# A token sum in eight pieces, filler matmuls around the start and the end, and a reordered tail that ScalarE shares

### What is the reference?

```python
# x: (8, 1024, 256), 16 heads of 16
qkv = _layernorm(x) @ Wqkv                   # q, k, v; q_rot, k_rot = rotated q, k
num = exp(q_rot @ k_rot.T * scale)
den = sum(exp(q @ k.T * scale), axis=-1)     # unrotated, and not masked
y = where(causal, num / den, 0) @ v
x = x + y @ Wout + bout

xf = _layernorm(x).reshape(-1, 256)
out_shared = square(relu(xf @ Ws1)) @ Ws2    # the shared expert
logits = xf @ Wr                             # 8 experts
rw = softmax(top_k(logits, 2)); prob = trunc(onehot @ rw)   # 0 unless a weight is 1
out_routed = sum over e of prob[e] * (square(relu(xf @ W1[e])) @ W2[e])
x = x + out_shared + out_routed
```

### Which lines change?

GpSimd's sum of the input and the bias, one instruction over 8 token blocks, becomes eight instructions, one for each block, of which the last signals. TensorE gets matmuls of the identity with itself, into a PSUM tile whose content isn't used: 22 at the start, 3 behind each tile of transposes, 30 and 22 between the first projection and the first scores, and 9, 3 and 4 in the tail. The tail's tiles stand in another order. ScalarE copies t2 tiles 0 and 1 and does Relu and Square of all four up tiles; VectorE reads the rest in an order of its own. The logits are computed with the tokens as rows, 128 tokens by 8 experts at a time, instead of transposed ones that are then transposed back. Head of the tail's list and changed parts:

```diff
+END_TILES = [("norm", 0), ("acc", 2), ("acc", 3), ("t2", 2), ("t2", 3), ("norm", 1), ("acc", 0), ("acc", 1), ("up", 2),
+             ("up", 3), ("logits", 1), ("down", 2), ("down", 3), ("t2", 0), ("t2", 1), ("logits", 0), ("up", 0), ("up", 1),
+             ("down", 0), ("routed", 0), ("down", 1)]
+END_READ = [("norm", 0), ("acc", 2), ("acc", 3), ("t2", 2), ("t2", 3), ("norm", 1), ("acc", 0), ("acc", 1), ("logits", 1),
+            ("down", 2), ("down", 3), ("logits", 0), ("down", 0), ("routed", 0), ("down", 1)]
+END_COPIED = [("up", 2), ("up", 3), ("t2", 0), ("t2", 1), ("up", 0), ("up", 1)]
+END_BUSY = {("norm", 1): 9, ("acc", 0): 3, ("t2", 0): 4}
+WARM_UP = (22, 3, 3, 30, 22)
...
-                            nc.gpsimd.tensor_tensor(x_acc[:, :, :], x_in[:, :, :],
-                                                    bias[:, :].unsqueeze(1).to_broadcast([P, NB, D]), ALU.add
-                                                    ).then_inc(x_copied, 1)
+                            for i in range(NB):
+                                last_copy = nc.gpsimd.tensor_tensor(x_acc[:, i, :], x_in[:, i, :], bias[:, :], ALU.add)
+                            last_copy.then_inc(x_copied, 1)
...
-            exp_gap(B - 1)
+            for tile in END_COPIED:
+                n, (what, t) = END_TILES.index(tile), tile
+                if tile == ("up", 1):
+                    exp_gap(B - 1)
+                act.wait_ge(end_full, n + 1)
+                if what == "t2":
+                    nc.scalar.activation(xn2t[:, :, 2 * t * P:(2 * t + 2) * P], bank(n).rearrange("p (k n) -> p k n", k=KC),
+                                         ACT.Copy).then_inc(end_copied, 1)
+                else:
+                    h = hidden2[:, t % 2, :]
+                    nc.scalar.activation(h, bank(n)[:, 0:2 * P], ACT.Relu).then_inc(end_copied, 1)
+                    act.drain()
+                    nc.scalar.activation(h, h, ACT.Square).then_inc(hidden_ready, 1)
...
+            def keep_busy(count):
+                for _ in range(count):
+                    nc.tensor.matmul(side[:, 0:P], ident[:, :], ident[:, :], start=True, stop=True)
+
             pe.wait_ge(consts, 5)
+            keep_busy(WARM_UP[0])
...
                 elif what == "logits":
-                    pe.wait_ge(end_taken, END_TILES.index(("logits_t", t)) + 1)
-                    for i in range(2):
-                        mm = nc.tensor.transpose(side[:, i * P:(i + 1) * P], logits_t[:, i * P:(i + 1) * P], ident[:, :])
+                    for i in range(NB // 2):
+                        if i % 2 == 0:
+                            end_read(("t2", 2 * t + i // 2))
+                        for k in range(KC):
+                            mm = nc.tensor.matmul(side[:, i * E:(i + 1) * E], xn2t[:, k, (4 * t + i) * P:(4 * t + i + 1) * P],
+                                                  wr_sb[:, k, 0:E], start=k == 0, stop=k == KC - 1)
...
             for t in range(4):
                 xt_tile(0, t, bank(t))
+                keep_busy(WARM_UP[1] if t < 3 else WARM_UP[2])
...
             pe.wait_ge(more_loaded, 16 * MORE_LOADS)
+            keep_busy(WARM_UP[3])
             pe.wait_ge(raw_ready, 2)
             pe.wait_ge(taken["qk"], 2)
+            pe.wait_ge(first_sent[1], 16)
+            keep_busy(WARM_UP[4])
             batch(0, True, False)
...
             for n in range(IN_LOOP, len(END_TILES)):
-                pe.wait_ge(end_taken, n - 2 * RING + 1)
+                if END_TILES[n] in END_BUSY:
+                    end_read(END_TILES[IN_LOOP - 1])
+                    keep_busy(END_BUSY[END_TILES[n]])
+                if n >= 2 * RING:
+                    end_read(END_TILES[n - 2 * RING])
                 end_tile(n, bank(n))
```

More of the change, by code:

```diff
@@ L276, in block @@
         end_taken = sem("end_taken")
+        end_copied = sem("end_copied")
         raw_of = [raw[:, :], y_sb[:, 0, 0:HALF]]
@@ L748, in experts, with end_read @@
                     pe.sem_inc(full["gen"], TILES["gen"])
+            def end_read(tile):
+                if tile in END_COPIED:
+                    pe.wait_ge(end_copied, END_COPIED.index(tile) + 1)
+                else:
+                    pe.wait_ge(end_taken, END_READ.index(tile) + 1)
             def end_tile(n, side):
@@ L758, in end_tile @@
                 elif what == "acc":
-                    pe.wait_ge(end_taken, END_TILES.index(("norm", 1 - t // 2)) + 1)
+                    end_read(("norm", 1 - t // 2))
                     for i in range(2):
@@ L768, in end_tile @@
                                                      xn[:, t % 2, i, k * P:(k + 1) * P], ident[:, :])
[L769 to L776, removed]
-                elif what == "logits":
-                    pe.wait_ge(end_taken, END_TILES.index(("logits_t", t)) + 1)
-                    for i in range(2):
-                        mm = nc.tensor.transpose(side[:, i * P:(i + 1) * P], logits_t[:, i * P:(i + 1) * P], ident[:, :])
+                elif what == "logits":
+                    for i in range(NB // 2):
[4 more added lines that the diff above has]
+                                                  wr_sb[:, k, 0:E], start=k == 0, stop=k == KC - 1)
                 elif what == "up":
-                    pe.wait_ge(end_taken, END_TILES.index(("t2", t)) + 1)
+                    end_read(("t2", t))
                     for k in range(KC):
@@ L1096, in ffn_tile, with end_tile @@
                     dve.drain().then_inc(out_ready, 1)
-            def end_tile(n, side):
-                what, t = END_TILES[n]
+            def end_tile(tile, side):
+                what, t = tile
                 b = B - 1
@@ L1103, in end_tile @@
                     spread_reciprocals((t,))
-                if what == "routed":
+                if tile == ("down", 0):
                     route(b)
-                dve.wait_ge(end_full, n + 1)
+                dve.wait_ge(end_full, END_TILES.index(tile) + 1)
                 if what == "norm":
@@ L1124, in end_tile @@
                                           ).then_inc(end_taken, 1)
-                elif what == "logits_t":
-                    nc.vector.tensor_copy(logits_t[0:P // 2, :], side[0:P // 2, 0:2 * P]).then_inc(end_taken, 1)
                 elif what == "logits":
                     half = slice(t * NB // 2, (t + 1) * NB // 2)
-                    nc.vector.tensor_copy(logits[:, half, :].rearrange("p (j i) e -> p i j e", i=2),
-                                          side[:, 0:2 * P].rearrange("p (i j e) -> p i j e", i=2, j=4)[:, :, 0:2, 0:E]
+                    nc.vector.tensor_copy(logits[:, half, :].rearrange("p i e -> p (i e)"), side[:, 0:E * NB // 2]
                                           ).then_inc(end_taken, 1)
@@ L1137, in end_tile @@
                         nc.vector.tensor_tensor(gap[:, :], top[:, :, 1], top[:, :, 0], ALU.subtract).then_inc(gap_ready, 1)
[L1138 to L1142, removed]
                 elif what == "down":
@@ L1220, in batch @@
                         if kind == "end":
-                            end_tile(t, side)
+                            end_tile(END_READ[t], side)
                         elif kind == "v":
@@ L1291, in _ @@
             low_reciprocals(last_b, G - 1)
-            for n in range(IN_LOOP, len(END_TILES)):
-                end_tile(n, bank(n))
+            for tile in END_READ[IN_LOOP:]:
+                end_tile(tile, bank(END_TILES.index(tile)))
             experts(last_b)
```

### Where does the old version spend its time?

One profiled execution on the slowest core, in us unless ns is written; L12 is line 12 of the kernel. 1 busy time (PEld: TensorE's weight loads), 2 busy tenths in 40 slices (PEclk: granted clock), 3 DMA queues, 4 the chain that ended last, 5 costly groups with the idle time before them and its releaser, 6 DMA issues.

```text
span 1654.7 us, 25505 instructions
## 1 busy us (share of the span) xinstructions
PE 1483.4 (90%) x8226; PEld 572.7 (35%) x8226; DVE 851.1 (51%) x1961; ACT 1587.1 (96%) x2641; POOL 521.9 (32%) x863
## 2 busy tenths in 40 slices
PE   4888989999999989999899899989999999999986
PEld 2322333333333333333343343333333333333334
DVE  5334434765346653566445653566434665356416
ACT  2999999999999999999999999999999999999992
POOL 3324133432234322333332323334133432234310
PEclk8998999999999999999999999999999999999998
DMA  5532233331434313333234234333243421433300
GB/s 160 156 99 80 86 106 115 120 101 55 131 115 131 111 44 122 122 124 106 80 118 124 94 96 131 100 121 97 73 131 115 141 93 42 135 113 103 115 27 26
DMA packets 95389, 172.05 MB, mean 104 GB/s; under 512 B 15696, under 2 KB 82256, under 8 KB 83152
## 3 DMA queue, kind: packets, MB, share of 16 engines
q1 hardware_dynamic: 94656, 169.55, 32.7%
q10 hardware_dynamic: 592, 0.79, 0.2%
HBM read 111.55 MB, written 58.72 MB: 103 GB/s over the span
## 4 chain that ended last, share of the span: by engine, by line
ACT 88%; PE 6%; issue 4%; DVE 1%; DMA 1%; DVEq 0%; ACTq 0%; POOL 0%; SPq 0%; POOLq 0%
ACT scores L541 57%; ACT probs L551 27%; ACT probs L553 4%; PE scores L599 2%; PE y_ps L628 1%; PE side L638 1%; PE scores L606 1%; PE scores L657 0%; DMA x_in<-in_L_attn_x 0%; PE side L657 0%; PE scores L647 0%; PE scores L773 0%; ACTq L315 0%; PE scores L784 0%; DVEq L894 0%
## 5 line engine op out<-in xcount | busy, mean ns | idle before, releaser
L541 ACT ACTIVATE scores<-scores 128x1024 f32<-128x1024 f32 x1024 | 1067.6, 1122 | 16.8 <-PE scores L599 16.5
L599 PE MATMUL scores<-stack 96*128 96x512 bf16 x2048 | 585.3, 385 | 77.8 <-ACT scores L541 40.1
L551 ACT ACTIVATE probs<-scores 128x1024 f32<-128x1024 f32 x512 | 491.7, 1111 | 2.8 <-PE scores L606 1.7
L606 PE MATMUL scores<-stack 96*128 96x512 bf16 (+3 forms) x1536 | 335.0, 330 | 46.7 <-ACT scores L541 37.6
L438 POOL TENSOR_SCALAR_AFFINE_SELECT probs<-probs 128x256 f32<-128x256 f32 (+1 forms) x640 | 240.8, 403 | 387.7 <-ACT probs L551 219.0
L628 PE MATMUL y_ps<-probs,v_sb 128*32 128x512 f32 (+3 forms) x3072 | 331.8, 504 | 5.1 <-POOL probs L438 5.1
L599 PEld LDWEIGHTS scores<-stack 96*128 96x128 bf16 x2048 | 152.6, 97 | 486.1 <-ACT scores L541 209.9
L541 ACT ACTIVATION_READ_ACCUMULATOR scores<-scores 128x1 f32 x1024 | 300.5, 293 | 0.0
L448 POOL TENSOR_TENSOR parts<-rest,parts 128x512 bf16<-128x512 f32 x124 | 143.2, 1155 | 292.8 <-DVE parts L961 292.8
L606 PEld LDWEIGHTS scores<-stack 96*128 96x128 bf16 x1536 | 116.9, 98 | 300.1 <-ACT scores L541 154.5
L446 POOL TENSOR_TENSOR rot<-raw,cos_sb 128x512 f32<-128x512 f32 x62 | 89.3, 1440 | 390.2 <-DVEq L971 390.2
(11 more groups left out here) (141 smaller groups left out, 1062.0 us busy)
## 6 DMA issues: line engine op xcount, KB each, us to landing
stack<-qk_parts SPq DMA_DIRECT2D x756, 128.0 KB, 2.6
qk_parts<-parts SPq DMA_DIRECT2D x127, 384.0 KB, 2.6
out<-x_mid SPq DMA_DIRECT2D x32, 256.0 KB, 2.9
x_in<-in_L_attn_x SPq DMA_DIRECT2D x7, 1024.0 KB, 5.3
stack<-qk_parts SPq DMA_DIRECT2D x18, 64.0 KB, 2.3
x_in<-in_L_attn_x SPq DMA_DIRECT2D x2, 512.0 KB, 4.4
probs<-in_L_attn_Wqkv SPq DMA_DIRECT2D x1, 512.0 KB, 5.7
cos_sb<-in_cos SPq DMA_DIRECT2D x1, 512.0 KB, 6.5
```

The costliest lines, as they stand in the source:

```text
L541: nc.scalar.activation(src, src, ACT.Exp, scale=SCALE, accum_out=den[:, g % 2, i, j:j + 1]).then_inc(exp_done, 1)
L551: nc.scalar.activation(probs[:, chunk % 2, j, :], src, ACT.Exp, scale=SCALE).then_inc(exp_done, 1)
L599: mm = nc.tensor.matmul(tile[:, half * HALF:(half + 1) * HALF], q[:, j, i * P:(i + 1) * P], k[:, j, half * HALF:(half + 1) * HALF], start= ...
L606: mm = nc.tensor.matmul(tile[:, col:col + n], k[:, h, i * P:(i + 1) * P], q[:, h, q0:q0 + n], start=True, stop=True)
```

### How long did it take before?

| | |
|---|---|
| median of three runs | 1656.29 us (1655.34 to 1660.13) |
| profiled execution | 1656.43 us, span 1654.7 us |
| ScalarE busy | 1587.1 us (96%) |
| TensorE matmul busy | 1483.4 us (90%) |
| VectorE busy | 851.1 us (51%) |
| GpSimd busy | 521.9 us (32%) |
| last scores exponential ends, row sum included | 1625.34 us |

### What was predicted before the run?

The prediction took ScalarE's exponentials to bound the loop and most of the gain to lie in the two ends: 1656.3 - 0.5 (pieces) - 3.5 (head) - 5.4 (tail) = 1646.9 us, given as 1647.0 us, range 1642.5 to 1651.0 us.

### Did it help?

New time over old: 0.9982, so close to no change.

The changed kernel took 1653.24 us (median of 20 runs, 1650.41 to 1655.51) and the kernel before 1655.91 us (20 runs, 1652.32 to 1660.13). The ratio is 0.9982 with a 95% interval of 0.9976 to 0.9988, so it is about 3 us (0.18%) faster, and not the 9 us that were forecast. The profiled execution took 1653.4 us, with a span of 1651.7 us.

What follows compares the result with a forecast made beforehand.

Steps and rivals of the forecast that it cites:

- The loop is bound by ScalarE: Loop: ScalarE's exponentials set its time; its listed waits for TensorE's scores are about 4 us from 80 to 1620 us.
- the sum in eight pieces is worth 0.5 us: Loop: GpSimd's input sum, holding it 4.53 us in each of eight batches, was split; estimated gain 0.5 us.
- The head brings 3.5 us: Before the steady exponentials: fillers end the projection 2 us earlier, and full-clock first scores gain about 1.5 us more.
- The tail brings 5.4 us: After the last exponential: earlier low-token accumulation and less VectorE work bring the last sum from 1650.82 to about 1645.4 us.
- The last stretch: End of the tail: copies and activations on ScalarE relieve VectorE, part of the tail's 5.4 us.
- The prediction's strongest way to a slower kernel: Head and tail: low-clock fillers, about 0.48 us each, delay real work 5 and 3 us; 1657 us; slower by over 0.3%: 0.02.

### Why was the prediction wrong: the tail paid, the head did not?

**The main cause of the 3 us is the tail.** With the fillers of the head taken out of the changed kernel, its time was 1651.19 us against 1655.64 us for the kernel before (ratio 0.9975), and with the sum in one piece as well, which leaves the tail alone, 1650.68 us against 1655.78 us (0.9956). The head's fillers alone gave 1656.26 us against 1655.78 us (1.0001).

**The loop is bound by ScalarE, and the sum in eight pieces is worth 0.5 us.** The first half held: ScalarE waited for TensorE's scores for 3.6 us between 80 and 1620 us before and for 3.8 us after. The 0.5 us didn't come: alone in the kernel before the pieces gave a ratio of 1.0003, and the changed kernel with the sum in one instruction took 1653.04 us.

**The head brings 3.5 us.** This step failed. The forecast took the 5.81 us of the first projection, and the low clock at the first scores, as fixed properties of the kernel, and took a lead at the third exponential for a lead at the end. Of that lead 0.1 us was left at the end of the last exponential.
- Without any filler the projection took 5.81 us and 5.30 us in two profiled executions with the old tail, and 3.67 us in two with the new one, so its slow pace wasn't a cost that only fillers remove. In the kernel before it shows in the weight loads, 0.34 us each at first and 0.19 us later; the granted clock of the profile reads 1.00 all along there. The Trainium skill, page "TensorE: Matmul & The Clock Gate", section "What's actually happening", says that the monitor behind the clock doesn't start with the kernel, so that the point of the rise differs between runs. The four traces agree that the time of the same eight instructions differs; they don't show that it differs by chance, as the two slow ones have one tail and the two fast ones the other.
- The 22 fillers at the start ran until the first transposes began, at 12.93 us instead of 12.37 us. The projection started at 17.63 us instead of 17.03 us; from the first transposes to it 4.7 us passed in both kernels, so the three fillers behind each tile of transposes took nothing.
- The first scores started at 33.68 us, where 32.5 us had been forecast (34.50 us before). With the full clock behind them the third exponential was 2.7 us ahead. But TensorE then waited for VectorE's copy of the next projection, at 38.38 us, which itself waited for the DMA that sends the rotated parts. The seventh exponential was 1.7 us ahead, and at 42.03 us it was no earlier than in the changed kernel without the head's fillers (41.93 us).
- Near 94 us a stretch at 1.2 GHz fell on a projection tile, and 1.4 us of the lead went there; 0.3 us were left at the 60th exponential and 0.1 us at the last. In the profiled execution of the kernel before with the head's fillers alone that stretch didn't fall there and 1.9 us were left, yet its median is that of the kernel before.

**The tail brings 5.4 us.** The forecast was right as far as VectorE's first sum on the accumulated tile of the low tokens. The accumulation of the output projection for the low tokens came 3.3 us earlier and was done in 1.12 us instead of 1.81 us, so that this sum came 4.0 us earlier, where 3.8 us had been forecast. From the last exponential's row sum to VectorE's last sum it took 26.2 us before and 22.0 us after, which is 4.1 us. Two terms were mis-sized.
- The last stretch: copies and activations on ScalarE were to bring another 1.6 us. In this execution 0.2 us came of it, as TensorE ran the last stretch at 1.2 GHz and two up tiles took 3.76 us, where 1.97 us were measured for them at the full clock. With less of it at the low clock, in the changed kernel without head fillers, the whole tail took 20.4 us, 5.8 us below the kernel before and close to the forecast. Two other executions of this tail, one of them with the head's fillers, had 20.4 us too.
- The end: the forecast ended at the last sum. The last store took 3.9 us to land where it had taken 2.2 us, and the span ended 4.4 us behind the last sum instead of 3.2 us.

The new order, the work moved to ScalarE and the direct logits were only run together, so how they share the tail's gain is not shown. The tail's fillers have no part in it that could be measured.

**The prediction's strongest way to a slower kernel was that the fillers would run at the low clock and stand in front of real work, 1657 us.** It didn't come to that. The 22 ahead of the first scores were done 0.77 us before the stacked data came, and ran at the full clock. What fillers did in the tail was to move the low clock: without them the accumulations took 3.75 us instead of 1.97 us, the up tiles 1.97 us instead of 3.76 us, and the ratio was 0.9982 with and without.

In the profiled execution the sum is 0.1 us (head and loop) + 4.1 us (tail) - 1.2 us (behind the last sum) = 3.0 us, the difference of the spans of 1654.7 us and 1651.7 us.

**What stays open** is why the tail gained less with the head's fillers than without them. Against the kernel before, the medians are 2.7 us lower with both, and 3.0 us with the sum in one instruction; without the head's fillers they are 4.5 us and 5.1 us lower (the last on five runs). Both pairs point to a cost of about 2 us, yet the head's fillers alone in the kernel before cost 0.5 us by the medians, with a ratio of 1.0001 (0.9992 to 1.0010). Low-clock stretches that meet the projection tiles more often would be one way: the stretch near 94 us was in four of the five profiled executions with head fillers and in one of the four without. But the loop, from the seventh exponential to the last row sum, took 1581.9 to 1586.0 us with them and 1581.6 to 1585.3 us without, so one trace of each kernel doesn't tell them apart. The 20 executions of the changed kernel also fall in two groups, nine of 1650.4 to 1651.3 us and eleven of 1653.1 to 1655.5 us, and the profiled one is of the slower group; what parts them wasn't found.

### What carries over to other kernels?

A lead won ahead of a pipelined loop is worth what is left of it where the loop first waits for something else: look for the next transfer that the first steps need, here the copy behind the second DMA trip, before counting it. A slow clock in one profile of a start need not be a fixed cost, so compare two executions before paying with fillers. In a tail, put the head of the longest dependent chain first in the order; here that, with copies and activations given to an idle engine, direct logits and no filler in the tail, cut it from 26.2 us to 20.6 us.

### What did the runs show of the hardware that was not expected?

- TensorE's clock fell while the engine was busy. In the changed kernel it ran 16 logits matmuls of 8 columns from 1637.50 us on, and while matmuls and weight loads were both busy all the time from 1638 us on, the granted clock fell from 1.00 to 0.50:

```profile
1637.00:1638.00 1.00, 0.86 (x9) 0.66 (x7) 0.86 (x5) 0.95 (x2) 0.00 (x0) 1.00 0.00 0
1638.00:1639.00 1.00, 1.00 (x10) 1.00 (x10) 0.57 (x1) 0.00 (x0) 0.00 (x0) 0.94 0.21 74
1639.00:1640.00 1.00, 1.00 (x5) 1.00 (x6) 0.17 (x1) 0.00 (x0) 0.00 (x0) 0.50 0.96 314
```

  The Trainium skill, page "TensorE: Matmul & The Clock Gate", section "What's actually happening", says that how busy the array has recently been sets the clock. Here the fall came at a busy share of 1.00 in the profile. What brought it isn't settled: with the tail's fillers left out, the same 16 matmuls ran from 1641.50 us, and the clock stayed at 1.00 through the two up tiles behind them.
- Behind the last sum two instruction loads (so the profile names what these two DMA queues move) were in flight together with the last store, which landed 3.9 us after its issue instead of about 2.2 us. This is the DMA view of the changed kernel from 1645 to 1652 us:

```profile
q8 instruction: 1, 0.02, 0.9%
q14 instruction: 1, 0.01, 0.7%
```

  The nine profiled executions fall in line. With two loads at the same time as the last store it took 3.9 and 4.2 us to land, with one at a time 2.8 to 3.1 us (four executions), and with the old tail, where no load ran beside it, 2.2 us (three executions). So this goes with the new tail. That the loads slowed the store is still argued from their being there at the same time; no run took them away.
- A sum of 128x2048 on GpSimd took 4.53 us in one instruction and 5.8 us in eight.
